# Ones multiplied while the coupling loads, readerless products from stage 1 on, and no fp32 turns in stages 18 to 21

### What is the reference?

```python
def _derivative(q, p, drive, coupling, bias):
    i_couple = jnp.tanh(q) @ coupling.T                 # 512 x 512 coupling
    dq = q - q ** 3 / 3.0 - p + drive + i_couple + bias
    dp = EPSILON * (q + ALPHA - BETA * p)
    return (dq, dp)
...
# 64 time steps in a scan, four _derivative calls in each (RK4): 256 stages in a row
x = x + _L0_cond_ref(cond_2048, cond_2048, x, L0_cond_coupling, L0_cond_bias)
# then: scale_shift = emb @ W_emb + b_emb; modulated RMS norm; QKV; 16 heads of attention; out projection
x = x + _L1_cond_ref(x, cond_2048[:, None, :], L1_cond_W_emb, L1_cond_b_emb, L1_cond_g_norm,
                     L1_cond_W_qkv, L1_cond_g_q, L1_cond_g_k, L1_cond_W_out)
```

### Which lines change?

A tile of ones in fp16 (`warm`, 128 x 512) is written by VectorE as its first instruction. TensorE multiplies it with itself, 512 columns at a time, into PSUM bank 6, which is not in use then: 30 times ahead of the product that spreads the maximum, 14 times behind it, and once ahead of each wait for a tile of `coup_lo`. The two fill products now run in every stage from 1 on, slots 1 to 16 included; the third one, ahead of `input_ready`, is left out in the stages that follow a slot with `w_emb` products. The four fp32 transposes of slots 18 to 21 are gone, and these slots have the fill products of their neighbours.

```diff
+        warm = sb("warm", [P, N], F16)
...
+        def emb_at(slot):
+            return EMB_AT <= slot < EMB_AT + 2 * C * C // EMB_PER_SLOT
...
-        FILL_FROM, OPEN_AT, OPEN_TURNS, FILL_PIECE = 17, (18, 19, 20, 21), 4, 256
+        FILL_FROM, FILL_PIECE = 1, 256
+        WARM_FIRST, WARM_SCALE, WARM_LOW = 30, 14, 1
...
+            def warm_up(count):
+                for _ in range(count):
+                    pe.matmul(psum[:, 6, :], warm[:, 0:P], warm[:, :], start=True, stop=True)
...
                     for k in range(C):
+                        warm_up(WARM_LOW)
                         pe.wait_ge(coup_lo_ready, k + 1)
                         products(coup_lo, tanh_first, [k], range(C))
-                if n >= FILL_FROM and n not in OPEN_AT and halves_at(n - 1) < 3:
+                if n >= FILL_FROM and halves_at(n - 1) < 3 and not emb_at(n - 1):
                     pe.wait_ge(input_ready, 2 * n + 1)
                     fill(1)
...
-                if n in OPEN_AT:
-                    for _ in range(OPEN_TURNS):
-                        pe.transpose(psum[:, 7, 0:P], ident[:, :], ident[:, :])
-                elif n >= FILL_FROM:
+                if n >= FILL_FROM:
                     fill(2)
...
+            pe.wait_ge(warm_ready, 1)
+            warm_up(WARM_FIRST)
             pe.wait_ge(ones_ready, 1)
             pe.wait_ge(max_ready1, C + 1)
             pe.matmul(psum[:, 7, 0:1], ones[:, :], coup_max[:, C:C + 1], start=True, stop=True).then_inc(max_spread, 1)
+            warm_up(WARM_SCALE)
...
+            dve.memset(warm[:, :], 1.0).then_inc(warm_ready, 1)
             find_scale()
```

More of the change, by code:

```diff
@@ L260, in fhn_attention_program @@
         x_in = [sem(f"x_in{k}") for k in range(XCH)]
+        warm_ready = sem("warm_ready")
         ident_zero, ident_ready, ones_ready, half_ready, zeros_ready = (
@@ L485, in background @@
             def background(slot):
-                if EMB_AT <= slot < EMB_AT + 2 * C * C // EMB_PER_SLOT:
+                if emb_at(slot):
                     if slot == EMB_AT:
```

### What does the profiler show before the change?

The page is one execution under the profiler, slowest core; times in us unless marked ns, Lnnn a source line. Parts: engine busy times, 40 slices in busy tenths (PEclk is TensorE's granted clock), DMA queues, the critical chain, the costliest instruction groups (busy, mean ns, idle before and its releaser), DMA issues.

```text
span 465.6 us, 23093 instructions; the slowest of 8 cores (459.0 to 465.6 us)
## 1 busy us (share of the span) xinstructions
PE 428.8 (92%) x7140; PEld 318.0 (68%) x7140; DVE 414.4 (89%) x2639; ACT 316.9 (68%) x1699; POOL 294.3 (63%) x628
## 2 busy tenths in 40 slices
PE   0499999999999999999999999999999996699995
PEld 0399767766777677677767777776767674477773
DVE  2899799999999999999999999999999977699961
ACT  1457475677878787877788787868775856466541
POOL 2338587357788778868677878787787760033343
PEclk9999999999999999999999999999999999799999
DMA  7980000010002001100200020002001103443531
GB/s 163 329 321 10 3 3 4 4 27 3 4 4 71 4 4 34 42 4 3 72 4 4 5 69 5 4 6 71 2 4 37 39 1 92 158 137 93 176 121 69
DMA packets 10410, 25.65 MB, mean 55 GB/s; under 512 B 1712, under 2 KB 1712, under 8 KB 9904
## 3 DMA queue, kind: packets, MB, share of 16 engines
q1 hardware_dynamic: 9712, 23.60, 16.3%
q10 hardware_dynamic: 576, 0.56, 0.4%
HBM read 15.77 MB, written 8.39 MB: 52 GB/s over the span
## 4 chain that ended last, share of the span: by engine, by line
PE 77%; DVE 9%; DMA 4%; issue 4%; ACT 3%; POOL 1%; POOLq 0%; ACTq 0%; SPq 0%; DVEq 0%
PE psum L581 27%; PE psum L569 16%; PE psum L593 16%; PE psum L704 5%; PE psum L661 3%; DVE stage_out L1126 2%; PE psum L495 2%; PE psum L588 2%; PE psum L681 2%; DMA coup_f<-coup_T 2%; PE psum L670 2%; DVE tanh_delta L1175 1%; DMA x_all<-v_scratch 1%; PE psum L532 1%; DVE psum L1150 1%
## 5 line engine op out<-in xcount | busy, mean ns | idle before, releaser
L581 PEld LDWEIGHTS psum<-tanh_delta,coup_hi 128*128 128x128 f16 x4096 | 121.6, 97 | 36.7 <-DVE tanh_delta L1175 14.5
L581 PE MATMUL psum<-tanh_delta,coup_hi 128*128 128x16 f16 x4096 | 144.6, 170 | 1.6 <-DVE tanh_delta L1175 0.9
L593 PE MATMUL psum<-coup_hi,ident 128*128 128x256 f16 x628 | 125.3, 271 | 1.7 <-DVE stage_out L1126 1.5
L871 ACT ACTIVATE tanh_f<-stage_out 128x32 f32<-128x32 f32 x384 | 67.5, 221 | 66.8 <-DVE stage_out L1126 65.1
L1421 POOL TENSOR_TENSOR pd_part<-p_part,drive 128x64 f32<-128x64 f32 x192 | 59.9, 325 | 44.6 <-ACT p_part L857 44.4
L1126 DVE TENSOR_TENSOR stage_out<-psum,known 128x32 f32<-128x32 f32 x512 | 74.4, 185 | 7.3 <-PE psum L581 4.3
L1150 DVE SCALAR_TENSOR_TENSOR psum<-stage_out,psum 128x64 f32<-128x64 f32 x320 | 70.5, 220 | 0.0
L593 PEld LDWEIGHTS psum<-coup_hi,ident 128*128 128x128 f16 x628 | 43.7, 96 | 35.1 <-issue 32.8
L581 PEld LDWEIGHTS psum<-tanh_moved,coup_lo 128*128 128x128 f16 x1000 | 46.8, 98 | 23.9 <-issue 16.9
L581 PE MATMUL psum<-tanh_moved,coup_lo 128*128 128x16 f16 x1000 | 61.7, 170 | 0.9 <-DVE stage_out L1126 0.6
L1175 DVE TENSOR_TENSOR tanh_delta<-tanh_f,psum 128x32 f16<-128x32 f32 x384 | 59.0, 187 | 1.7 <-ACT tanh_f L871 0.9
(11 more groups left out here) (163 smaller groups left out, 942.9 us busy)
## 6 DMA issues: line engine op xcount, KB each, us to landing
x_all<-v_scratch SPq DMA_DIRECT2D x8, 512.0 KB, 4.3
v_scratch<-v_row SPq DMA_DIRECT2D x14, 256.0 KB
wqkv_f<-w_qkv SPq DMA_DIRECT2D x1, 3072.0 KB, 24.6
x_all<-x_T SPq DMA_DIRECT2D x4, 512.0 KB, 25.3
wemb_f<-w_emb SPq DMA_DIRECT2D x1, 2048.0 KB, 16.1
x_scratch<-x_row SPq DMA_DIRECT2D x8, 256.0 KB
x_in<-x_scratch SPq DMA_DIRECT2D x8, 256.0 KB, 4.1
out<-wemb_f SPq DMA_DIRECT2D x8, 256.0 KB, 4.5
```

The costliest lines, as they stand in the source:

```text
L581: mm = pe.matmul(ps_chunk(chunk), w[:, k, chunk * P:(chunk + 1) * P], x[:, k, :], start=(anew and k == 0 and chunk % 2 == 0), stop=(k == C ...
L593: pe.matmul(ps_fill[:, 0:FILL_PIECE], ident_16[:, :], coup_hi[:, 0, 0:FILL_PIECE], start=False, stop=True, skip_group_check=True)
L871: act.activation(tanh_of(n)[:, half], stage_in(n)[:, half], ACT.Tanh, scale=to_q[s]).then_inc(tanh_f32_ready, 1)
```

### How long did it take before?

| what | before |
|---|---|
| median time | 465.32 us |
| profiled execution, span of its slowest core (core 7) | 465.6 us |
| spans of the eight cores | 459.0 to 465.6 us |
| TensorE busy in the span | 428.8 us (92%) |
| VectorE busy in the span | 414.4 us (89%) |
| granted TensorE clock, 0 to 400 us of core 7 | 1.00 |
| granted TensorE clock, 400 to 410 us of core 7 | 0.66 |
| last coupling maximum ready, product with `ones` starts (core 7) | 11.57 us |
| first product with `coup_hi` starts (core 7) | 16.12 us |
| last `coup_lo` tile ready (core 7) | 19.07 us |
| two fill products, start to start of what follows, at 54.93 us | 0.38 us |
| two fill products, start to start of what follows, at 61.75 us | 0.26 us |

### What was expected?

TensorE at its lower level, 1.2 GHz, was taken to bound slots 5 to 21. Gains of 4.2 and 0.9 us made 5.1 us for core 7, taken as 4.6 us: 460.7 us, range 458.0 to 463.6 us.

### Faster or slower?

The kernel now needs 0.65% more time.

The kernel became slower: 468.54 us (median of four runs, 467.73 to 469.25) against 465.69 us before (median of four runs, 464.83 to 466.31). The ratio is 1.0065, with a 95% interval of 1.0048 to 1.0083.

The account below looks back on a forecast made before the run.

Parts of the forecast that it names:

- TensorE bounds slots 5 to 21 at its lower level: Slots 5 to 21: TensorE sets the pace at 1.2 GHz; two fills take 0.38 us there against 0.26 us later.
- the products of the tile of ones raise the level before the first stage, at no cost: Before the first stage: 30 products bring 2.4 GHz after 4 to 6 us and end before the maximum at 11.57 us.
- the level then holds through slots 1 to 16: Slots 1 to 16: TensorE stays at 2.4 GHz, reached before the first stage; assumed for the 5.1 us gain.
- main sum: Slots 5 to 21 on core 7: gains of 4.2 and 0.9 us, together 5.1 us, taken as 4.6 us.
- the strongest way to the other side: Level lost in gaps before the first stage: fills in 16 slots add 6.1 us, 470 us; chance of slower 0.09.
- the fp32 products behind slots 1 to 16 (four records in each) shrink with the clock: Slots 5 to 16: fp32 records shrink as transposes did, 1.09 to 0.63 us, leaving room for fills of 0.26 us.
- slots 17 to 22 take 6.70 us, a gain of 4.2 us: Five slots, 17 to 21, on core 7: from 10.92 us to 6.70 us at the higher level, 4.2 us back.
- smaller gain for slots 5 to 16: Slots 5 to 16: each falls from 1.41 to 1.34 us, which other engines need; twelve slots give 0.9 us.

Follow-up runs that it names:

- the eight kernels: The kernel before, the changed kernel and the six follow-up variants of these two, measured at 463.25 to 469.19 us.

### Why was the prediction wrong?

**The main cause.** The change makes the kernel slower because it puts two fill products of 256 columns, without a reader, into each of the slots (stages of the recurrence) 1 to 16, and TensorE, which sets the pace there, executes them at its lower level of 1.2 GHz. Such a slot went from 1.41 to 1.84 us, slots 1 to 17 from 23.74 to 29.15 us. With the fills alone moved back to slot 17, and all else of the change kept, the kernel took 463.25 us instead of 468.54 us (ratios to the kernel before 0.9948 and 1.0065).

The steps of the prediction, one by one:

- **That TensorE bounds slots 5 to 21 at its lower level, though the granted clock reads 1.00: right.** With the whole change but without any products of ones, two fills take 0.38 us in slots of 1.84 us, beside a granted clock that reads 1.00. The Trainium skill, in "TensorE: Matmul & The Clock Gate", section "Seeing it yourself", warns that the recorded events of this clock have been observed to be unreliable; this trace agrees as far as the column goes: its 1.00 stands beside distances between starts that belong to the lower level.
- **That the products of the tile of ones raise the level before the first stage, at no cost: right.** Thirty took 8.50 us and ended before the largest coupling entry was there, at 10.99 us. Without any ones the kernel took 468.32 us, against 468.54 us with them. The same page of the Trainium skill, section "What's actually happening", has the clock throttled by default and released by activity; the trace agrees, with products of 512 columns that start 0.42 us apart at first and 0.22 us apart from 6.3 us on.
- **That the level then holds through slots 1 to 16: wrong, and this is the step that failed.** The prediction took it for granted for its main sum. It named the failure as the strongest way to the other side, with 470 us and a chance of 0.09 for any slower time, and put it down to the gaps before the first stage alone. The level fell at 19.3 us, behind a stretch where TensorE was busy for 2.85 of 4 us. It is not only that stretch: with more ones to fill it, the level held until 24.4 us, three slots took 1.32 us each, and then it fell, with TensorE busy for 4.00 us of the 4 before it; the kernel took 469.19 us. In the changed kernel TensorE was then busy for 28.00 of 28.00 us at a granted clock of 0.50, with the slots' sixteen-column products and two fills of 256 columns in each. The Trainium skill, in "TensorE: Matmul & The Clock Gate", section "HAM oscillation — how this bites in real kernels", gives as the rule to leave no long idle gaps. Here the measurement differs from it, and decides: the level fell, and stayed low, with no such gap.
- **That the fp32 products behind slots 1 to 16 (four records in each) shrink with the clock, so that the fills find room: right at the higher level, and of no use at the lower.** They went from 0.85 to 0.50 us in the three slots that had it, and a slot with both fills took 1.33 us, as forecast (1.34 us).
- **That slots 17 to 22 take 6.70 us, a gain of 4.2 us: wrong in consequence, and too large from the start.** They took 8.75 us (9.61 before, medians over the cores). The level rose only after some slots of QKV products, at 54 to 63 us. A gain of 0.9 us was left, from two fills (0.38 us) in place of four transposes (0.9 us together) at the lower level. The 4.2 us were read from core 7, where these slots had taken 10.92 us; from the median of 9.61 us to 6.70 us it would have been 2.9 us, which is 1.3 us less, where the prediction took 0.5 us off for the other cores. (Its smaller gain for slots 5 to 16, twelve times 0.07 us, is 0.84 us and not 0.9 us.)
- **Not in the prediction at all: the memset that writes the ones.** With this one VectorE instruction added to the kernel before and nothing else, the kernel took 464.23 us against 465.82 us, ratio 0.9956, that is 2.0 us less. Without it the change would have cost about 2.9 + 2.0 = 4.9 us.

Step by step, each kernel's ratio against the one before it in the row and taken of 465.7 us: the memset alone -2.0; the ones multiplied as well +0.1 (0.9959 against 0.9956, nothing); the four fp32 transposes of slots 18 to 21 out -0.5 (0.9948 against 0.9959, within the intervals); the fills from slot 1 +5.4. As these are steps of one row they must add up to the whole, +3.0; the medians differ by 2.85 us. The other side's working lay near: it had 6.1 us for the fills, 1.5 us back for the transposes, and no memset.

### What carries over to other kernels?

Work without a reader that is to hold TensorE's clock was free here only where the clock was already high and another engine set the pace (slots 1 to 3 took 1.32 us with the fills at the higher level, and 1.35 us without any fills in the kernel before); at the lower level two fills cost 0.44 us instead of 0.23 us, and here on the critical path. So ask first whether the level survives the stage into which it is put, and answer it by the spacing of products of many columns there, not by the busy share and not by a granted clock that still reads 1.00 from the start. And where a change adds even one instruction to another engine's stream, run that instruction alone before its gain or loss is put down to the rest.

### What did the runs show of the hardware?

- The granted clock read 1.00 for the first 53 us and more in a kernel whose two fills took 0.38 us all that time; in kernels where the ones had raised the level first, the same fills at the same 0.38 us stand beside 0.50. In these runs only a fall that follows a rise shows in the column.
- TensorE stayed at the lower level while busy for 28.00 of 28.00 us with sixteen-column products, weight loads and two 256-column products a slot, and rose to the higher one within some slots once products of 256 and 512 columns of the projection joined them, at 57 us on core 4 and at 54 to 63 us on the eight cores.
- The sixteen-column products were hardly faster at the higher level: sixteen of them took 0.42 us (21.53 to 21.95 us, at the higher level with ones in every gap) and 0.43 us (29.28 to 29.71 us, at the lower, with the fills from slot 17). So they lose little to the clock, while two fills went from 0.23 to 0.44 us of the chain and four fp32 records from 0.50 to 0.85 us. The Trainium skill, in "TensorE: Matmul & The Clock Gate", section "Wait — 56ns, not 53.3ns?", states a floor of about 25 ns from start to start however few the columns; 0.42 / 16 = 26 ns agrees.
- Behind the start of slot 255 the clock fell once more on most cores, between 386 and 410 us, and the cores differed by it: that part took 87.9 us where it did not fall, 88.8 us with about 3 us at the lower level and 92.0 us with about 7 us (medians over all profiled cores of the eight kernels).
- VectorE pauses for about 0.3 us at fixed places of its instruction stream, multiples of 128 records apart in these traces, which lengthened slots 12, 53, 94, 125 and 156 of the kernel before; one added memset put other instructions at these places and was worth 0.4% of the time.
